# Moving the ends of TensorE's loop in an iterated convolution pipeline

**Profiler page.** One profiled execution on the slowest core, in us unless ns is written; L12 is line 12 of the kernel. 1 busy time (PEld: TensorE's weight loads), 2 busy tenths in 40 slices (PEclk: granted clock), 3 DMA queues, 4 the chain that ended last, 5 costly groups with the idle time before them and its releaser, 6 DMA issues.

```text
span 199.5 us, 12932 instructions; the slowest of 8 cores (197.9 to 199.5 us)
## 1 busy us (share of the span) xinstructions
PE 187.1 (94%) x5900; PEld 160.2 (80%) x5900; DVE 146.0 (73%) x614; ACT 102.4 (51%) x365; POOL 11.1 (6%) x23
## 2 busy tenths in 40 slices
PE   8999999999889999999999999999999999999994
PEld 6748579668778888988888889888888898888762
DVE  2799888675767777787777777877777778777552
ACT  2686674473345445445454454454544544555182
POOL 5350700000000000000000000000000000000000
PEclk9999999999999999999999999999999999999999
DMA  2791000000000000000000000000000000000001
GB/s 75 122 283 45 5 0 0 5 3 3 3 3 2 0 0 0 0 0 0 3 0 0 0 0 0 0 0 2 0 0 0 2 0 0 2 0 0 7 0 39
DMA packets 1489, 3.01 MB, mean 15 GB/s; under 512 B 288, under 2 KB 800, under 8 KB 1472
## 3 DMA queue, kind: packets, MB, share of 16 engines
q1 hardware_dynamic: 1360, 2.69, 5.7%
q10 hardware_dynamic: 112, 0.11, 0.2%
HBM read 2.60 MB, written 0.20 MB: 14 GB/s over the span
## 4 chain that ended last, share of the span: by engine, by line
PE 75%; ACT 14%; DVE 6%; issue 3%; DVEq 0%
PE image L1101 26%; PE image L1082 21%; PE sums L1116 9%; ACT ry L516 4%; ACT image L514 4%; PE image L921 3%; DVE hf L857 3%; ACT sums L522 3%; PE image L1131 3%; ACT sums L520 2%; PE image L1278 1%; PE image L967 1%; PE image L1053 1%; PE image L959 1%; PE sums L959 1%
## 5 line engine op out<-in xcount | busy, mean ns | idle before, releaser
L1082 PE MATMUL image<-hf,band 64*64 64x64 f32 x2352 | 61.2, 221 | 7.1 <-DVE hf L857 6.1
L1082 PEld LDWEIGHTS image<-hf,band 64*64 64x64 f32 x2352 | 52.2, 134 | 12.7 <-DVE hf L857 9.4
L1101 PE MATMUL image<-nf,band 64*64 64x64 f32 x2400 | 58.0, 221 | 0.2
L1101 PEld LDWEIGHTS image<-nf,band 64*64 64x64 f32 x2400 | 52.3, 134 | 2.2 <-issue 0.5
L514 ACT ACTIVATE image<-image 128x162 f32<-128x162 f32 (+1 forms) x96 | 24.6, 257 | 43.0 <-PE image L1082 40.3
L831 DVE SCALAR_TENSOR_TENSOR rt<-image,ry 128x162 f32<-128x162 f32 (+1 forms) x96 | 27.1, 282 | 19.2 <-ACT ry L516 17.9
L1116 PE MATMUL sums<-hf,con 128*64 128x64 f32 x600 | 32.0, 234 | 0.1
L850 DVE SCALAR_TENSOR_TENSOR hf<-image,hf 128x128 f32<-128x128 f32 (+1 forms) x100 | 25.4, 254 | 8.3 <-PE image L1101 7.2
L857 DVE SCALAR_TENSOR_TENSOR hf<-sums,hf 128x128 f32<-128x128 f32 (+1 forms) x100 | 25.3, 254 | 6.1 <-ACT sums L522 5.4
L1116 PEld LDWEIGHTS sums<-hf,con 128*64 128x64 f32 x600 | 23.6, 136 | 5.8 <-DVE hf L850 0.3
L843 DVE SCALAR_TENSOR_TENSOR nf<-rt,ru 128x162 f32<-128x162 f32 (+1 forms) x96 | 27.0, 281 | 1.7
(11 more groups left out here) (190 smaller groups left out, 159.1 us busy)
## 6 DMA issues: line engine op xcount, KB each, us to landing
band<-in_band SPq DMA_DIRECT2D x1, 768.0 KB, 9.5
con<-in_con SPq DMA_DIRECT2D x1, 504.0 KB, 6.9
w<-in_w SPq DMA_DIRECT2D x1, 336.0 KB, 10.5
w<-in_w SPq DMA_DIRECT2D x1, 288.0 KB, 9.1
xw<-in_xw SPq DMA_DIRECT2D x1, 192.0 KB, 3.3
x<-in_x SPq DMA_DIRECT2D x1, 192.0 KB, 10.5
out<-out_t SPq DMA_DIRECT2D x2, 96.0 KB, 1.8
wqkv<-in_wqkv ACTq DMA_DIRECT2D x1, 108.0 KB, 3.5
```

What stands on the lines that cost most here:

```text
L1082: mm = nc.tensor.matmul(outer(out, dy, dx), band[rows, 1, c, n], square(hf[rows, j, c]), start=(n == 0), stop=(n == len(NEAR) - 1), skip_g ...
L1101: mm = nc.tensor.matmul(square(out), band[rows, 0, q, n], outer(nf[rows, j, q], dy, dx), start=(n == 0), stop=(n == len(NEAR) - 1), skip_g ...
```

**Starting point.**

| | before |
|---|---|
| time, median of 3 runs | 200.85 us (200.81 to 201.27) |
| the profiled execution | 201.3 us, span 199.5 us on the slowest core (197.9 to 199.5 over the cores) |
| granted TensorE clock | 1.0 on all cores (0.999 on core 5) |
| busy on the slowest core | PE 187.1 us (94%), weight load 160.2 (80%), VectorE 146.0 (73%), ScalarE 102.4 (51%) |
| products of reconstruction (L1082) / correlation (L1101) / sums (L1116) | 2352 / 2400 / 600 |

**Reference program.**

```python
def step(h, _):
    recon = conv2d(h, wt, HEADS)               # "reconstruction"
    nu = x / jnp.maximum(recon, EPS)
    h = h * conv2d(nu, wp, HEADS)              # "correlation"
    h = h / jnp.maximum(h.sum(axis=1, keepdims=True), EPS)   # "factor sums"
    return (h, None)
h, _ = lax.scan(step, h, None, length=ITERS)   # ITERS = 25
```

**Patch.** TensorE's loop began at image 1's reconstruction, with one correlation and next reconstruction ahead of it and image 1's reconstruction written out once more behind it, 23 passes. Now it begins at image 0's correlation and ends with image 1's reconstruction, 24 passes, and only the last correlation and sums stand behind it. The sequence of operations that TensorE carries out is the same; the other engines' programs are untouched.

```diff
             pe.wait_ge(S["k_cent"], 1)
-            correlations_and_sums()
-            next_reconstruction()
-            with pe.Fori(0, ITERS - 2):
+            with pe.Fori(0, ITERS - 1):
+                correlations_and_sums()
+                next_reconstruction()
                 reconstruct(1, 1)
                 reconstruct(1, 0)
-                correlations_and_sums()
-                next_reconstruction()
-            reconstruct(1, 1)
-            reconstruct(1, 0)
             correlations_and_sums()
             sums_of_image_1()
```

**Predicted.** The prediction took TensorE as the bound in the iterations. It added +2.3 us for 23 uncovered branches and -0.87 us for late code, sum +1.4 us, giving 202.3 us, range 199.8 to 204.8.

**After the run.** The edit cost 1.4% of the run time.

| | before | changed |
|---|---|---|
| time, median | 201.00 us (200.79 to 201.95, 6 runs) | 203.88 us (203.84 to 204.41, 6 runs) |
| ratio | | 1.0144, 95% interval 1.0129 to 1.0159 |
| median span of the cores of die 0 / die 1 | 198.8 / 198.8 us | 201.4 / 201.3 us |
| granted TensorE clock | 1.0 (core 5: 0.999) | 1.0 on all cores |

The change cost 2.88 us. All engines carried out the same operations on the same data (PE 5900 products and 5900 weight loads in both).

The account below looks back on a forecast made before the run.

Parts of the forecast that it names:

- the price of the uncovered branch: Between image 1's reconstruction and image 0's correlation: the closing branch costs 0.1 us, 23 times, +2.3 us.
- the bound of 0.39 us: Ahead of image 1's reconstruction, where the old loop closed: the branch fits inside this hole of the weight queue.
- the argument that a delay at this place is not absorbed later: At the new closing place: image 1's hole is counted from TensorE's own sums, so each pass keeps the branch's delay.
- The second term: In the old loop's first pass: the second hole, read as code arriving late, should go, -0.87 us.
- The rival: At the new closing place: the sequencer runs ahead and hides the branch wholly, 200.0 us; chance of faster 0.34.

**Why the prediction had the direction right and half the size.**

**The main cause.** The kernel became slower because the loop's closing branch moved from a place where TensorE waits for VectorE anyway to one where its work runs on without a wait, and is paid there in every pass: 0.14 us, 5.83 us a pass instead of 5.69. With two passes in the loop's body the passes that close the loop took 5.82 us and those that do not 5.69, in one and the same kernel, and the time fell from 203.88 to 202.72 us. Only the loop's closing, a register add and the taken branch, differs between these passes. With an empty loop of one turn put at that place in the kernel before, and nothing else, the pass took 5.78 us and the kernel 203.36.

**The step that failed: the price of the uncovered branch.** The forecast took a quarter of the 0.39 us hole in which the branch had been hidden, 0.1 us, and so 2.3 us over 23 passes; no row stood behind the quarter. Measured it is 0.14 us, 23 x 0.14 = 3.2 us, which is 0.9 of the 1.5 us that the forecast of +1.4 fell short. The number of passes, the bound of 0.39 us and the argument that a delay at this place is not absorbed later held, but for 0.02 to 0.03 us that come back in each pass: the hole ahead of image 1's reconstruction stayed 0.39 us, though no branch stood in it any more.

**The second term was too large: code that arrives late.** The first pass of the old loop had a hole of 0.87 us, read as code arriving late, and the forecast took the whole of it off, -0.87 us, from one core. On the eight cores of the kernel before that hole measures 0.59, 0.59, 0.87, 0.87, 0.58, 0.60, 0.59 and 0.32 us; the core with the longest span happened to show the longest. The hole did go, as forecast. But the new loop gives part back: on seven cores the second closing, on one the fifth, took 0.17 us more than the others, with a block of code fetched close behind it, and the first closing shows a hole of the same kind (0.24 us). With 0.59 us saved and about 2 x 0.17 = 0.34 given back (an estimate for the first), the sum is +3.2 - 0.59 + 0.34 = +2.95 us; measured were +2.88, which leaves -0.3 for the term. The traces of one execution of each kernel size the term from another side: from the first correlation to the last reconstruction of image 1 the eight cores took 136.90 us on average before and 139.63 after, 2.73 us more, which leaves -0.5 beside the 3.2. So the term is some -0.3 to -0.5 us, an estimate, and not -0.87. With the first pass written out again ahead of the new loop the kernel took 204.25 us, 0.37 more than the changed kernel, but the intervals of the two overlap, so these times do not settle what the cover of the first pass saved.

**The rival: a sequencer far enough ahead hides the branch.** The forecast also allowed that the sequencer runs ahead of the array and hides the branch wholly, with a chance of 0.34 for "faster". That did not come: the taken branch shows 0.16 us at the seam. The last closing, whose branch is not taken, costs 0.02 to 0.03 us; whether it is hidden or merely short, no run tells. With an empty loop of two turns instead of one at that place in the old loop, a register add and a taken branch more cost 0.36 us a pass, in one run. One reading that fits these numbers is that the taken branch takes more than 0.16 us and that the sequencer's lead covers the rest. It is not shown: the lead itself was not measured.

**What is excluded.** Not the place of the code: with the loop moved to the start of a block the steady pass stayed at 5.82 us, and with a body twice as long the branch cost the same. Not the cover of the first pass: with that undone the pass was 5.82 us as well. Not the rotation as such: its passes without the branch take 5.69 us. The clock was 1.0 in both kernels.

The Trainium skill, page "Advanced Engine Details and Errata", section Control Flow Timing, puts a compare-and-branch near 108 ns. By that figure 23 of them would have been 2.5 us, an estimate, against the 3.2 us of the 0.14 us measured here; the 0.36 us of the empty loop's turn holds a register add besides, and no run has the branch alone.

**What to carry to other kernels.**

Close a hardware loop where its engine waits for another one anyway, and ahead of that wait: here the branch was free in a hole of 0.39 us. It was free also one operation later, between two parts of the reconstruction (201.32 us, ratio 1.0007 to the kernel before); there the next part's wait for VectorE or the slower products ahead may have covered it, which was not told apart. At a place where the work runs on it cost 0.14 us a pass. A smaller program saves the late code once, a bad seam is paid in every pass: 23 x 0.14 = 3.2 us against 0.3 to 0.5. To see such a cost, subtract the starts of the groups on both sides of the seam, as the gap may be too short to be listed as idle time, and read a one-time hole on every core before it goes into a sum.

**What the runs showed of the hardware that was not expected.**

- With the changed loop's first instruction put at the start of a block of code, TensorE stood idle for 2.34 to 2.91 us at the loop's entry on every core. On the slowest core the granted clock was 0.56 in the 6.60 us behind that hole; on four cores it stayed at 1.0, behind holes of 2.69 to 2.91 us. The kernel took 207.36 us. Laying a loop out on a block of code was not free.
- In an empty loop, behind that loop's other sequencer work, a taken branch cost 0.36 us a pass with its register add, more than the 0.14 us that the jump over a body of 216 pairs showed, and a jump over twice that body cost no more than one over it. How far a loop jumps was a poor guide to its price.
- The holes for late code stand 128 pairs of load and product apart. By their places the changed loop touches three blocks of code, and with its start moved to a block's first slot it touches two; both ran steady passes of 5.82 to 5.83 us. The Trainium skill, page "Runtime: NRT & Kernel Launch", section Instruction fetch mechanics, speaks of blocks of 256 instructions, with which the 128 pairs agree, and of a fetch whenever a taken branch goes to code outside a window of two blocks. Here the measurement decides: a steady closing of the three-block loop shows no such fetch, as the list of queues has 7 packets of code in the whole span, fewer than the 23 jumps back.
